# Attention spread over the feed-forward of the preceding token block, with half-array matmuls for both attention products

### What is the reference?

```python
x = x + _layernorm(_L0_attn_ref(_layernorm(x), Wq, Wk, Wv, Wo, bo))   # 16 heads of 64, D = 1024
x = x + _layernorm(_L0_ffn_ref(_layernorm(x), ...))
# attention, no mask, 4096 keys
attn = softmax(q k^T / 8); out = (attn v) @ Wo + bo
# feed-forward, D_IN 1024, D_HID 4096, each scale a row scale of a ternary matrix
h = silu(x w1^T * s1) * (x w2^T * s2)
h = gelu(h h1^T * sh1); h = gelu(h h2^T * sh2); out = h w3^T * s3
```

### What was edited?

Tokens are taken in 8 blocks of 512. Keys, values and queries of all tokens are projected first and stored in DRAM; the normalized, transposed input of all tokens stays in SBUF meanwhile. Attention of block 0 is spread over the projections, and attention of block b over the feed-forward of block b-1. The unit is a "burst" of 256 keys for one head pair (1024 bursts): four score matmuls with 64 rows (banks 0 to 3), one exponential over 128x2048, and, in the next burst, four value matmuls with 64 stationary columns each, that write to partitions 0 to 63 and 64 to 127 of bank 4. Value matmuls no longer carry columns of ones: VectorE adds the exponentials up in float32, and two pairs of matmuls with ones, on a bf16 split into a high and a low part, sum them over partitions once per 16 bursts. All other matmul groups go in turn to banks 5 to 7 ("filler"). VectorE evicts them to SBUF with the scale applied, and ScalarE's silu and gelu read SBUF. All weights of output projection and feed-forward are cast once to bf16 in DRAM (90 slabs) and loaded from there, once for each of the 8 blocks, in 5 slots.

```diff
--- before.py
+++ after.py
+def make_order():
...
+    for b in range(NB + 1):
+        def between(i):
+            if b:
+                group(("W", b - 1, i // 4, i % 4), HC)
+            else:
+                for key in late[2 * i:2 * i + 2]:
+                    group(key, DC)
+        if b < NB:
+            point("z", b)
+            for t in range(4):
+                group(("Z", b, 0, t), NHP)
+            for t in range(4):
+                group(("Z", b, 1, t), NHP)
+                if t:
+                    point("res", b, t - 1)
+            between(0)
+            point("res", b, 3)
+            point("ln2", b, 0)
+            between(1)
+            point("ln2", b, 1)
+            group(("X", b, 0), 1)
+            between(2)
+            point("ln2", b, 2)
+            group(("X", b, 1), 1)
+            between(3)
+            point("ln2", b, 3)
+            group(("X", b, 2), 1)
+            between(4)
+            group(("X", b, 3), 1)
+            between(5)
+            between(6)
+            between(7)
+        else:
+            for i in range(8):
+                between(i)
+            break
+        if b:
+            point("ln3", b - 1)
+        for s in range(HC // 4 + 1):
+            if s < HC // 4:
+                for i in range(4):
+                    group(("U", b, 4 * s + i), DC)
+                    if b and s == 1:
+                        point("fin", b - 1, i)
+            if s:
+                for i in range(4):
+                    group(("G", b, 4 * s - 4 + i), DC)
+        for s in range(2):
+            for oc in range(HC):
+                group(("H", b, s, oc), HC)
...
+    fall = []
+    lead, gap = 8, 10
+    for b in range(NB):
+        end = z_at[b] - lead * gap - 16
+        if b == 0:
+            to = pair_at[1:] + [end]
+            for hp in range(NHP):
+                fall += [pair_at[hp] + i * (to[hp] - pair_at[hp]) // BPP for i in range(BPP)]
+        else:
+            fall += [start + i * gap for i in range(lead)]
+            first = start + lead * gap
+            n = NHP * BPP - lead
+            fall += [first + i * (end - first) // n for i in range(n)]
+        start = end
+    for i in range(lead):
+        fall.append(start + i * gap)
...
-        vx = [at("vx0", 4 * NU * 192, BF16, 0), at("vx1", 4 * NU * 192, BF16, 48)]
-        pt = [at(f"pt{i}", 1024, BF16, 128 + 2 * i) for i in range(8)]
-        slab = [at(f"slab{i}", 4096, BF16, 16 + 8 * i) for i in range(4)]
+        vt = [at("vt0", T, BF16, 16), at("vt1", T, BF16, 24)]
+        pt = [at("pt0", 2048, BF16, 34), at("pt1", 2048, BF16, 38)]
+        acc = at("acc", 2048, F32, 42)
+        slab = [at(f"slab{i}", 4096, BF16, 138 + 8 * i) for i in range(NSLOT)]
...
+            for what, n in WB.items():
+                if n >= 4:
+                    e.wait_ge(cast[n % 4], 16 * (n // 4))
+                e.dma_start(wb_s[n], w_h[what[0]][what[1]]).then_inc(cast[n % 4], 16)
             for n in range(len(SLABS)):
+                if n >= NSLOT:
+                    e.wait_ge(*released(n - NSLOT))
+                elif n < 2:
+                    e.wait_ge(*done(("K", NHP - 1, NB - 1)))
+                elif n == 2:
+                    e.wait_ge(*done(("V", 1, NU - 1)))
                 else:
+                    e.wait_ge(*done(("Q", NHP - 1, 4)))
+                m = WB[SLABS[n][0]]
+                if n < len(WB):
+                    e.wait_ge(cast[m % 4], 16 * (m // 4 + 1))
+                e.dma_start(slab[n % NSLOT][:, :], wb_s[m]).then_inc(slab_ld[n % NSLOT], 16)
...
-                    for h in range(2):
-                        mm = e.matmul(bank(2 * (t % 2) + h),
-                                      kT[hp % 2][64 * h:64 * h + 64, c * 128:(c + 1) * 128],
-                                      qT[hp % 2][64 * h:64 * h + 64, qg * 512:(qg + 1) * 512],
-                                      start=True, stop=True)
-                        mm = e.matmul(bank(4 + h), vt[:, off + 64 * h:off + 64 * h + 128],
-                                      pt[(t - 2) % 8][:, h * 512:(h + 1) * 512],
-                                      start=(c == 0), stop=(c == NU - 1))
+            def burst(k):
+                if k > NK:
+                    return
+                if k:
+                    e.wait_ge(p_exp, k)
+                if k < NK:
+                    i, s = divmod(k, BPP)
+                    if s == 0:
+                        e.wait_ge(kv_ld[i % 2], 48 * (i // 2 + 1))
+                    for c in range(2):
+                        for h in range(2):
+                            o = (2 * s + c) * 128
+                            mm = e.matmul(bank(2 * c + h),
+                                          kT[i % 2][64 * h:64 * h + 64, o:o + 128],
+                                          qT[i % 2][64 * h:64 * h + 64, :],
+                                          start=True, stop=True)
+                    mm.then_inc(s_mm, 1)
+                if k:
+                    i, s = divmod(k - 1, BPP)
+                    if s == 0 and i:
+                        e.wait_ge(os_ev, i)
+                    for c in range(2):
+                        for h in range(2):
+                            o = (2 * s + c) * 128 + 64 * h
+                            p = c * 1024 + h * 512
+                            mm = e.matmul(bank(4)[64 * h:64 * h + 64, :],
+                                          vt[i % 2][:, o:o + 64], pt[(k - 1) % 2][:, p:p + 512],
+                                          start=(s == 0 and c == 0),
+                                          stop=(s == BPP - 1 and c == 1))
+                    if s == BPP - 1:
+                        mm.then_inc(o_done, 1)
...
+                elif it[0] == "B":
+                    k = it[1]
+                    if k < NK:
+                        e.wait_ge(s_mm, k + 1)
+                        if k >= 2:
+                            e.wait_ge(p_sum, 2 * (k - 1))
+                        e.activation(pt[k % 2][:, :], PS[:, 0:2048], AF.Exp,
+                                     scale=0.125).then_inc(p_exp, 1)
+                    if late:
+                        gelu(*late)
+                        late = None
...
+            def sums(k, c):
+                p = pt[k % 2][:, c * 1024:(c + 1) * 1024]
+                a = acc[:, c * 1024:(c + 1) * 1024]
+                e.wait_ge(p_exp, k + 1)
+                if k % BPP == 0:
+                    if k:
+                        e.wait_ge(lo_ev, k // BPP)
+                    e.tensor_copy(a, p).then_inc(p_sum, 1)
+                else:
+                    e.wait_ge(p_sum, 2 * (k - 1) + c + 1)
+                    e.tensor_add(a, a, p).then_inc(p_sum, 1)
+            def o_out(i):
+                e.wait_ge(o_done, i + 1)
+                if i:
+                    e.wait_ge(o_norm, i)
+                e.tensor_copy(oS[:, :], bank(4)).then_inc(os_ev, 1)
...
+                elif kind == "H":
+                    b, s, oc = key[1:]
+                    n = HC * b + s * (HC // 2) + oc // 2
+                    if oc % 2 == 0:
+                        if s or oc >= 4:
+                            e.wait_ge(gelu_ev, n - 1)
+                        elif oc < 4:
+                            e.wait_ge(*drained(("G", b, HC - 1)))
+                    e.tensor_scalar(htmp[oc // 2 % 2][:, oc % 2 * 512:oc % 2 * 512 + 512], src,
+                                    scl[("h1", "h2")[s]][:, oc:oc + 1], None, ALU.mult) \
+                        .then_inc(d_ev, 1)
```

More of the change, by code:

```diff
@@ L15, with group, point, bursts @@
 EPS = 1e-5
[L18 to L30, removed]
+T, D, HID, NHP = 4096, 1024, 4096, 8
+DC = D // 128
+HC = HID // 128
+NU = T // 128
+NB = T // 512
+NP = NB * NHP
+BPP = 16
+NK = NP * BPP
+NSLOT = 5
+def make_order():
+    base = []
+    def group(key, n):
+        base.append(("mm", key, n))
+    def point(*what):
+        base.append(("at",) + what)
+    for u in range(4):
+        base.append(("T", u))
+    for g in range(NB):
+        todo = [("K", 0, g)] + [("V", 0, 4 * g + i) for i in range(4)]
+        if g == 0:
+            todo.append(("Q", 0, 0))
+        for i, key in enumerate(todo):
+            group(key, DC)
+            if g + 1 < NB and i < 4:
+                base.append(("T", 4 * (g + 1) + i))
+    late = [("Q", hp, g) for g in (2, 3, 4) for hp in range(NHP)]
+    early = [("Q", hp, g) for g in (1, 5, 6, 7) for hp in range(NHP)]
+    for key in [("K", 1, g) for g in range(6)]:
+        group(key, DC)
+    for hp in range(NHP):
+        point("pair", hp)
+        todo = []
+        if hp < NHP - 1:
+            todo += [("K", hp + 1, g) for g in range(0 if hp else 6, NB)] + [("Q", hp + 1, 0)]
+        if hp < 3:
+            todo += [("V", 1, c) for c in range(11 * hp, min(11 * hp + 11, NU))]
+        else:
+            n = 4 if hp < NHP - 1 else 16
+            todo += early[4 * (hp - 3):4 * (hp - 3) + n]
+        for key in todo:
+            group(key, DC)
+    for key in late[:8]:
```

(285 more changed lines are left out.)

1064 lines of the change are left out of this document (366 added, 698 removed).

### What does the profiler show before the change?

The page is one execution under the profiler, slowest core; times in us unless marked ns, Lnnn a source line. Parts: engine busy times, 40 slices in busy tenths (PEclk is TensorE's granted clock), DMA queues, the critical chain, the costliest instruction groups (busy, mean ns, idle before and its releaser), DMA issues.

```text
span 7260.4 us, 80639 instructions; the slowest of 8 cores (7255.8 to 7260.4 us)
## 1 busy us (share of the span) xinstructions
PE 7126.6 (98%) x33280; PEld 2869.2 (40%) x33280; DVE 1189.7 (16%) x1536; ACT 2628.3 (36%) x2769; POOL 206.5 (3%) x372
## 2 busy tenths in 40 slices
PE   8999999999999999999999999999999999999997
PEld 3222222222233444444444444444444444444443
DVE  5222222222265200000210000031100003000002
ACT  6999999999986211000011100011200001100000
POOL 0000000000000000000000000000000000000000
PEclk9999999999999999999999999999999999999999
DMA  6011111110133444444544444454444445444443
GB/s 178 33 42 37 39 37 36 40 45 34 45 120 119 96 90 90 76 76 76 116 82 96 78 76 76 76 122 76 99 76 76 77 76 120 78 78 76 77 76 81
DMA packets 98421, 562.07 MB, mean 77 GB/s; under 512 B 11408, under 2 KB 18576, under 8 KB 44432
## 3 DMA queue, kind: packets, MB, share of 16 engines
q0 software_dynamic: 52272, 377.51, 28.8%
q1 hardware_dynamic: 45792, 179.39, 7.1%
HBM read 885.06 MB, written 49.28 MB: 129 GB/s over the span
## 4 chain that ended last, share of the span: by engine, by line
PE 95%; DVE 3%; DMA 1%; issue 1%; ACT 0%; DVEq 0%; SPq 0%; ACTq 0%
PE PS L517 49%; PE PS L470 15%; PE PS L494 12%; PE PS L455 9%; PE PS L539 5%; PE PS L344 3%; PE PS L362 1%; DVE bst L660 1%; PE PS L407 1%; DMA yb<-x 1%; DVE oA L755 1%; DVE oB L756 1%; DVE ftm L879 0%; DVE l2tm L666 0%; DMA yt<-y_s 0%
## 5 line engine op out<-in xcount | busy, mean ns | idle before, releaser
L608 ACT ACTIVATE pt<-PS 128x1024 bf16<-128x1024 f32 x2048 | 2017.2, 1028 | 147.3 <-PE PS L455 109.0
L517 PE MATMUL PS<-HBa,slab 128*128 128x512 bf16 x8192 | 1772.7, 379 | 7.3 <-DVE HBa L855 7.3
L517 PE MATMUL PS<-HBb,slab 128*128 128x512 bf16 x8192 | 1768.7, 379 | 6.3 <-ACT HBb L649 6.3
L470 PE MATMUL PS<-pt,vx 128*128 128x512 bf16 x4096 | 1250.3, 384 | 43.4 <-DVE oA L755 29.4
L517 PEld LDWEIGHTS PS<-HBb,slab 128*128 128x128 bf16 x8192 | 801.3, 98 | 973.8 <-issue 8.2
L517 PEld LDWEIGHTS PS<-HBa,slab 128*128 128x128 bf16 x8192 | 800.2, 98 | 969.1 <-issue 9.2
L494 PE MATMUL PS<-lnT,slab 128*128 128x512 bf16 x4096 | 887.0, 379 | 2.5 <-ACT stmp L630 2.2
L455 PE MATMUL PS<-qT,kT 64*128 64x512 bf16 x4096 | 799.3, 386 | 2.6 <-ACT pt L608 1.0
L649 ACT ACTIVATE HBa<-PS,scl_h 128x1024 bf16<-128x1024 f32 x128 | 142.5, 1113 | 1632.6 <-PE PS L517 1632.6
L649 ACT ACTIVATE HBb<-PS,scl_h 128x1024 bf16<-128x1024 f32 x128 | 142.5, 1113 | 1250.0 <-PE PS L517 1249.6
L494 PEld LDWEIGHTS PS<-lnT,slab 128*128 128x128 bf16 x4096 | 400.4, 98 | 486.7 <-issue 4.5
(11 more groups left out here) (67 smaller groups left out, 1631.0 us busy)
## 6 DMA issues: line engine op xcount, KB each, us to landing
slab<-h1w POOLq DMA_DIRECT2D x128, 1024.0 KB, 8.9
slab<-h2w POOLq DMA_DIRECT2D x128, 1024.0 KB, 8.9
lnr<-ln_s SPq DMA_DIRECT2D x56, 1024.0 KB, 4.8
slab<-w1w POOLq DMA_DIRECT2D x32, 1024.0 KB, 10.0
slab<-w2w POOLq DMA_DIRECT2D x32, 1024.0 KB, 12.6
slab<-w3w POOLq DMA_DIRECT2D x32, 1024.0 KB, 8.9
yt<-x SPq DMA_DIRECT2D x48, 512.0 KB, 4.3
yt<-y_s SPq DMA_DIRECT2D x32, 512.0 KB, 6.9
```

The lines of the kernel that those rows point to most:

```text
L470: mm = e.matmul(bank(4 + h), vt[:, off + 64 * h:off + 64 * h + 128], pt[(t - 2) % 8][:, h * 512:(h + 1) * 512], start=(c == 0), stop=(c == ...
L517: mm = e.matmul(PS[:, p + hf * 512:p + hf * 512 + 512], slab[n % 4][:, ic * 128:(ic + 1) * 128], src[:, ic * TG + hf * 512:ic * TG + hf * ...
L608: e.activation(pt[t % 8][:, :], PS[:, p:p + 1024], AF.Exp, scale=0.125).then_inc(p_exp, 1)
```

### What were the times without the change?

| | |
|---|---|
| time, median of 3 (lowest to highest) | 7318.83 us (7262.11 to 8283.88) |
| profiled execution | 7261.94 us |
| its span | 7260.4 us |
| PE busy | 7126.6 us (98%), 33280 matmuls |
| PE weight load busy | 2869.2 us (40%) |
| ScalarE busy | 2628.3 us (36%), 2769 instructions |
| VectorE busy | 1189.7 us (16%), 1536 instructions |
| chain that ended last | PE 95%, DVE 3%, DMA 1%, issue 1% |
| DMA | 562.07 MB in packets, HBM read 885.06 MB |

### What was predicted before the run?

TensorE was taken to bound the kernel throughout: 5290 us of full matmuls, 1280 of bursts, 100 of transposes and row sums, 110 of start and end idle and 70 of block 0 stalls gave 6850 us, 8 in 10 between 6670 and 7100.

### What happened to the run time?

New time over old: 1.078, so slower.

The changed kernel takes 7839.56 us in its fastest run and 7837.9 us in the profiled span, against 7262.11 us before: a ratio of 1.078, with a 95% interval of 1.072 to 1.085. It is slower.

A forecast was written before the change was run, and what follows sets the result against it.

The forecast's parts named there:

- the sum: Whole kernel: full matmuls 5290, bursts 1280, transposes and row sums 100, start and end 110, block 0 stalls 70; 6850 us.
- slab traffic doubles per time: Slab loads: traffic doubles per time, but with bf16 sources and DMA engines 0.44 busy, no wait was expected.
- TensorE's terms: TensorE throughout: full matmuls at 0.215 us, 5290 us; bursts 1280 us; transposes and row sums 100 us; idle and stalls.
- A burst was put at 1.25 us: Attention on TensorE: two steps per burst, four slots, 0.86 us, plus one or two changes of array shape; 1.25 us.
- 80 us of idle at the start: Kernel start: the first 190 us were said to hold about 80 us idle, within 110 us for start and end.
- 70 of stalls: Block 0: 70 us of stalls, a burst every 7 matmuls, exponential up to 2 x 1.03 us, no second score banks.
- about 30 of transposes: Whole kernel: the forecast's term was 100 us for transposes and row sums together.
- The strongest rival: Bursts: value column halves in series, 0.43 us more, shape changes 0.4 us; about 7350 us. Within 2% 0.06, slower 0.04.
- ScalarE and VectorE hide all their work outside block 0: Outside block 0: a burst every 23 matmuls, 5 us filler plus 1.25, hides their work, table loads and row sums included.

The follow-up runs named there:

- the other order: Kernel without casts, but each burst's four value matmuls do both 128-key halves of head 0, then of head 1; 7185.51 us against 7178.21 us without the reordering.

### Why was the prediction wrong?

The forecast was 6850 us, between 6670 and 7100, faster; the kernel takes 7838 us, slower.

**The cause.** The change casts 90 slabs of weights to bf16 in DRAM before the first of them is loaded, and the sum had no term for that. One cast takes 9.6 us of all 16 DMA engines while four are in flight, some 860 us for all; they ran from 167 us to about 1070 us, at a DMA share of 1.0. With the casts left out, and the slabs read from float32 each time, block 0's first output projection, the first work that needs a slab, starts at 675 us instead of 1465 us, and the kernel takes 7178 us. From that projection on, the changed kernel takes 6373 us, and three variants that only changed how the casts were made took 6374, 6390 and 6382 us. All of the difference among them lies ahead of it.

**Its two parts.** First, the casts held up the attention's own transfers: with four in flight and packets of 21.8 KB, both queues moved the same 947 packets in 192 us, and a load of keys took 247 us instead of 6. Up to the projection TensorE waited 417 us for such loads and 435 us for exponentials, whose engine, ScalarE, stood waiting for stores of keys (434 us) and values (197 us); without casts these two waits of TensorE are 38 and 41 us. That is 774 of the 790 us. Either remedy alone, pieces of 2 KB or one cast in flight, brought the projection to 1209 or 1194 us, 256 to 272 us earlier. Then the second hold showed, which the changed kernel was too slow to reach: GpSimd's program puts all casts ahead of the first slab load, so that in these two kernels no slab was loaded before 1174 and 1184 us, and TensorE waited 262 and 383 us in one piece. Moving 18 casts behind that point gave 175 us more. The remaining 343 us, down to 675, are what the other 72 casts cost; they were not split further.

**The step that failed.** I wrote that the "slab traffic doubles per time, but sources are bf16 and the DMA engines are busy 0.44 now, so I expect no wait there". For the feed-forward that was right in its outcome: the share there is 0.42, and 29.0 us of waits for slabs are all there is after the projection (the traffic grew from 7 to 11 slabs in 100 us, which is less than double). But the bf16 sources have to be made, beside block 0's attention, and that was put at nothing. The share of 0.44 also was an average of the old feed-forward; the stretch that the casts fall in had to be looked at by itself. In the kernel before, a slab load with a cast takes 5.8 us of all 16 engines (28.8% of 7260 us for 360 MB) and lands after 8.9 us. An estimate from that, 90 times 5.8 to 8.9 us, is 520 to 800 us next to some 600 us of work.

**TensorE's terms held.** A burst was put at 1.25 us; a burst and 23 matmuls of filler repeat every 6.16 us, which leaves it 1.21. Up to the first output projection my terms give 1408 matmuls at 0.215, 137 bursts at 1.25 (128 of block 0 and 9 of the next), 80 us of idle at the start, 70 of stalls and about 30 of transposes, 654 us; without casts it took 675, with 78 us of stalls and 69 us of waits at the start. The 80 us came out by luck: the row that I took them from has TensorE busy for 161.96 of 190 us, which is 28 us of idle. The strongest rival, column halves in series and bursts of 1.7 to 1.8 us, is not what made the kernel slow.

**A smaller term was left at zero.** From the projection on my terms leave 6850 - 654 = 6196 us; it took 6373. I had said that ScalarE and VectorE hide all their work outside block 0. The waits of TensorE in the changed kernel from 1465 us on (us in total, times, longest):

```profile
PE PS L613 <- ACT pt L730: 86.5, 39, 7.9
PE PS L594 <- DVE HBa L854: 29.0, 14, 5.8
PE PS L594 <- DMA slab<-wb_s: 29.0, 13, 5.5
PE PS L581 <- DVE l2tm L780: 14.5, 2, 8.2
PE PS L594 <- DVE tmpg L848: 12.5, 7, 4.6
PE PS L594 <- DVE zb L872: 4.9, 2, 2.7
PE PS L594 <- ACT HBa L706: 2.3, 1, 2.3
```

They add up to 179 us. The largest row is an exponential that a burst comes for too early, 39 times in 6373 us, not in every burst. So the miss of 988 us is 790 us of casts, 21 us of the rest up to the projection, and 177 us behind it, which is the size of these waits. Even without casts the forecast would have been missed: 7178 us lies above 7100, with 129 us more behind the projection than in the changed kernel, where slabs are now read as float32.

### What carries over to other kernels?

A preparation that is done once (a cast, a layout change in DRAM) is a term of the sum: price it from a transfer of the same kind, by its landing time as well as by its share of the engines, and ask which stage it runs beside and which load stands behind it in the issuing engine's program. Keep few such transfers in flight: here short transfers on another queue waited for the long packets while more casts were queued. Issue each ahead of its first use and not all ahead of the first load. When several variants differ in time, look for one event that all of them share, here the first output projection; if the time behind it is the same in all, the cause lies ahead of it.

### What did the runs show of the hardware?

- While both DMA queues had work, they got nearly the same number of packets, whatever their size: in the changed kernel 947 and 947 in 192 us, 20.61 MB against 0.91 MB, and 4095 and 4037 from 200 to 1050 us. With one cast in flight instead of four, the other queue passed in the gaps: 162 packets of casts against 1155 in 40 us.
- A cast of 1 MB (bf16) from DRAM to DRAM came every 9.4 us with one in flight and every 9.8 us with four, though the share of the 16 engines was 0.66 with one and 0.985 with four. A share of nearly 1 thus doesn't tell what one transfer costs. With one in flight a cast landed in 8.9 us and took 6.2 us of the engines. A cast on its way to SBUF isn't much cheaper: in the kernel before it landed in 8.9 us, and in the kernel without casts 64 such loads took 61.4% of 600 us, 5.8 us each. 66 loads of bf16 slabs in the changed kernel took 32.5% of 600 us, 3.0 us each.
- Four matmuls with 64 stationary columns took 0.55 to 0.56 us in both orders, though in one of them neighbours write to the same half of the bank. The Trainium skill, "TensorE: Matmul & The Clock Gate", section "Part 3: Packing small matmuls — row/col tiling", tells that matmuls at different positions of the array run at the same time. That agrees with the order of the changed kernel; why the other order is no slower stays open.
